# Causal attention on one core: mask matmuls merged, and a unit's output scaled by ScalarE, VectorE and GpSimd in turn

## The chip, the cores and the metric

One core of a Trainium2 chip runs the whole program. The metric is device microseconds (us) of one execution. TensorE is called PE in the profile (PEld its weight loads), VectorE DVE, ScalarE ACT, GpSimd POOL; SP issues DMAs.

## The reference

Two transformer blocks follow each other on x of shape [2, 1024, 512]: attention and a LoRA mixture FFN, then attention and a FFN with 4-bit weights. The change touches attention alone, which both blocks have: 32 query heads of 16 columns, with 8 key and value heads in the first block and 32 in the second.

```python
scores = jnp.einsum('bkgqd,bkmd->bkgqm', qg, k) / np.sqrt(HEAD_DIM)
causal = jnp.tril(jnp.ones((s, s), dtype=bool))
scores = jnp.where(causal, scores, -jnp.inf)
attn = jax.nn.softmax(scores, axis=-1)
out = jnp.einsum('bkgqm,bkmd->bkgqd', attn, v)
...
scores = jnp.einsum('bnth,bnsh->bnts', q, k) * (1.0 / math.sqrt(h))
```

## The kernel before

`build` runs eight stages, one behind the other: projection, `attend`, output projection and FFN of the first block, then the same of the second. `attend` works in 16 units a block: 2 batch rows times 8 groups of 4 heads, a group as 2 pairs of heads that use the upper and lower half of PE's rows at once.

Scores are made twice. On the query side (entries "q") PE writes the scores of 128 queries against their keys to PSUM, with bf16 matmuls that add a large negative number above the diagonal (L722 for 128 columns and L725 for the last 64 of them), and DVE takes the row maximum (L868, L873). At the end of a unit's query entries DVE makes from these maxima the shift that the other side needs (`split`, L880 to L892), and SP carries it by DMA into the query stacks. On the key side (entries "k") PE writes scores with keys on the partitions and the shift already subtracted (L735), ACT takes the exponential to SBUF (L831), POOL clears what lies above the diagonal (L672), and PE multiplies by the values (L758), two key entries later. Of the values' 17 columns the last is ones, so the sum of the exponentials comes out beside the output. Each unit has 18 query and 18 key entries: 9 slots, times 2 pairs. A slot is 512 columns for each of two heads, cut into one or two segments; three of the nine query slots hold two segments that both end on a diagonal: 128 and 384 columns (twice), 256 and 256 (once).

When a unit's values are done, ACT copies the PSUM bank of the outputs to SBUF (`copy_out`, L821), PE transposes it in 8 pieces into a bank of the ring (`out_turn`, L766, the entry "o"), and DVE takes the reciprocal of the sums (L900) and multiplies the outputs by it into `units` (L904), both reading the bank.

The order is written out by `entries`: k0, q7 of the next unit, k1, q8, and so on; the output entry of the unit before stands behind k6 and q13; q17 stands behind k10, and q0 of the unit after that behind k11. Before the first unit an opening (`HEAD`) has 25 query entries alone. All entries share a ring of three PSUM tiles of two banks; `freed` makes PE wait, before it writes an entry, for the reader of the entry three places earlier:

```python
QUERY_SLOTS = [
    [(3, 0, 512)], [(0, 0, 128), (2, 0, 384)], [(1, 0, 256), (5, 512, 768)], [(4, 0, 512)], [(4, 512, 640), (6, 512, 896)],
...
sem = {"k": exp_done, "q": q_used, "o": out_scaled}[kind]
pe.wait_ge(sem, counted(w, (kind, i, ahead)))
```

On POOL, `mask` does a unit's diagonals and `stage` (L660) then copies the value rows of a later unit (128x136 elements in the first block, 128x544 in the second).

## Time and profile before

| | |
|---|---|
| median of 3 runs | 1892.51 us (1890.96 to 1895.24) |
| profiled execution | 1897.66 us, span 1895.9 us |
| mean granted clock of PE in it | 0.95 |
| PE busy | 1760.4 us, 93% |
| DVE busy | 1310.1 us, 69% |
| ACT busy | 919.6 us, 49% |
| POOL busy | 478.4 us, 25% |

The busy table is over eight stages with different limits; the attention blocks are the two stretches in which POOL's line of the 40 slices is low and even. What the change is worth has to be read from them, unit by unit: which engine is full there, and where the full one waits.

### The profile page before, as it was taken

How to read it: one execution, taken by the hardware profiler on the slowest of the kernel's cores; microseconds unless marked ns; L12 is line 12 of the kernel's file. 1: busy time of each engine (PE TensorE's matmuls, PEld its weight loads, DVE VectorE, ACT ScalarE, POOL GpSimd, SP SyncE). 2: the span in 40 equal slices, each digit the busy share in tenths (PEclk: the TensorE clock that was granted, in tenths of full speed). 3: DMA queues.
4: the chain of work that ended last, by engine and by line, in shares of the span. 5: the costliest groups of instructions: out<-in, count | busy, mean ns of one | idle time of the engine just before them, and what ended most of it. 6: DMA issues, size and time to landing. Idle time of an engine off the chain costs nothing. (4 is left out here: it accounts for less than half of the span.)

```text
span 1895.9 us, 35232 instructions
## 1 busy us (share of the span) xinstructions
PE 1760.4 (93%) x13696; PEld 1001.4 (53%) x13696; DVE 1310.1 (69%) x2152; ACT 919.6 (49%) x1154; POOL 478.4 (25%) x851
## 2 busy tenths in 40 slices
PE   6979999999999798899989999999987499999997
PEld 3544454454444454344444444455443278888886
DVE  5678999989943555455588999899919866545454
ACT  3205777777784343211126777777763333434332
POOL 4311222222221211433312222222226552000000
PEclk9977999999999899899959999999999699999999
DMA  8351233322300000225603455444234231000000
GB/s 324 127 126 24 39 49 53 55 44 39 54 4 1 0 1 0 78 89 136 174 2 52 57 70 70 61 57 62 36 96 117 55 78 39 23 1 23 1 23 23
DMA packets 57891, 112.04 MB, mean 59 GB/s; under 512 B 19687, under 2 KB 20727, under 8 KB 57224
## 3 DMA queue, kind: packets, MB, share of 16 engines
q1 hardware_dynamic: 54104, 98.81, 25.6%
q0 software_dynamic: 2048, 9.51, 1.7%
q8 instruction: 106, 1.74, 0.4%
q10 hardware_dynamic: 1584, 1.57, 0.2%
q14 instruction: 49, 0.40, 0.1%
HBM read 77.36 MB, written 32.51 MB: 58 GB/s over the span
## 5 line engine op out<-in xcount | busy, mean ns | idle before, releaser
L831 ACT ACTIVATE att_probs<-banks 128x1024 f32<-128x1024 f32 x576 | 587.5, 1026 | 297.0 <-PE banks L735 296.9
L873 DVE TENSOR_REDUCE att_chunk_max<-banks 128x2 f32<-128x1024 f32 (+2 forms) x640 | 628.7, 1010 | 68.2 <-PE banks L725 30.0
L672 POOL TENSOR_SCALAR_AFFINE_SELECT att_probs<-att_probs 128x256 f32<-128x256 f32 x512 | 199.6, 408 | 676.6 <-ACT att_probs L831 676.6
L758 PE MATMUL banks<-att_probs,att_v_unit 128*17 128x256 f32 (+1 forms) x5120 | 366.4, 368 | 0.9 <-POOL att_probs L672 0.3
L715 PE MATMUL banks<-att_k_stack,att_q_stack 48*128 48x512 f32 (+3 forms) x1536 | 312.8, 418 | 18.1 <-DVE att_chunk_max L873 9.2
L735 PE MATMUL banks<-att_q_stack,att_k_stack 50*128 50x512 f32 (+3 forms) x1536 | 294.6, 421 | 9.0 <-DVE att_chunk_max L873 6.9
L735 PEld LDWEIGHTS banks<-att_q_stack,att_k_stack 50*128 50x128 f32 x1536 | 132.2, 189 | 245.5 <-issue 176.8
L439 PE MATMUL banks<-proj_xT,w_front 128*128 128x512 f32 x416 | 186.8, 602 | 5.8 <-ACT proj_xT L234 5.8
L715 PEld LDWEIGHTS banks<-att_k_stack,att_q_stack 48*128 48x128 f32 x1536 | 155.8, 199 | 61.0 <-DVE att_chunk_max L873 18.5
L758 PEld LDWEIGHTS banks<-att_probs,att_v_unit 128*17 128x17 f32 x5120 | 91.5, 96 | 98.4 <-issue 71.9
L1533 PE MATMUL banks<-ffn_x_high,ffn_w_high 128*128 128x512 f32 (+1 forms) x352 | 139.2, 395 | 2.7 <-DVE ffn_x_low L1593 1.5
L1533 PE MATMUL banks<-ffn_x_low,ffn_w_high 128*128 128x512 f32 (+1 forms) x352 | 137.9, 392 | 0.0
L1533 PE MATMUL banks<-ffn_x_high,ffn_w_low 128*128 128x512 f32 (+1 forms) x352 | 137.7, 391 | 0.0
L1071 PE MATMUL banks<-w_o,out_xT 128*128 128x512 f32 x256 | 123.8, 630 | 11.3 <-ACT out_xT L234 11.3
L439 PEld LDWEIGHTS banks<-proj_xT,w_front 128*128 128x128 f32 x416 | 79.0, 193 | 101.3 <-issue 97.3
L413 ACT ACTIVATE units<-banks 128x128 f32<-128x128 f32 (+3 forms) x32 | 14.1, 440 | 228.0 <-PE banks L452 222.9
L722 PE MATMUL banks<-mask_q,pick 64*128 64x128 bf16 x1024 | 124.6, 239 | 0.0
L378 POOL TENSOR_TENSOR proj_straight<-proj_straight,proj_swapped 128x512 f32<-128x512 f32 x52 | 84.2, 1620 | 157.3 <-DVE proj_swapped L481 157.3
L1587 DVE TENSOR_TENSOR ffn_down_low<-w_down,ffn_down_high 128x512 fp32r<-128x512 f32 (+1 forms) x44 | 30.5, 694 | 127.5 <-ACT ffn_down_high L1464 127.5
L477 DVE TENSOR_TENSOR proj_straight<-banks,proj_cos 128x512 f32<-128x512 f32 x52 | 36.0, 692 | 113.6 <-PE banks L439 113.6
L968 POOL TENSOR_TENSOR ffn_tail_rstd<-ffn_tail_var,minus_half 128x1 f32<-128x1 f32 x32 | 20.8, 649 | 359.0 <-DVE ffn_tail_minus_mean L960 359.0
L725 PE MATMUL banks<-mask_q,pick 64*128 64x64 bf16 x1024 | 102.9, 197 | 0.0
(145 smaller groups left out, 2278.9 us busy)
## 6 DMA issues: line engine op xcount, KB each, us to landing
att_q_stack<-q_parts SPq DMA_DIRECT2D x192, 128.0 KB, 4.8
q_parts<-proj_parts SPq DMA_DIRECT2D x32, 512.0 KB, 3.3
att_k_stack<-k_parts SPq DMA_DIRECT2D x96, 128.0 KB, 6.4
k_parts<-proj_parts SPq DMA_DIRECT2D x20, 512.0 KB, 2.7
att_k_stack<-k_parts SPq DMA_DIRECT2D x96, 64.0 KB, 4.5
gate_up_room<-in_qweight_gu SPq DMA_DIRECT2D x8, 688.0 KB, 5.3
x<-in_x SPq DMA_DIRECT2D x4, 1024.0 KB, 10.9
out<-x SPq DMA_DIRECT2D x16, 256.0 KB, 2.1
```

Source lines behind the costliest of these rows:

```text
L378: pool.tensor_tensor(straight[i][:, :], straight[i][:, :], swapped[i][:, :], ALU.add).then_inc(rotated, 1)
L439: mm = nc.tensor.matmul(bank[:, :], wt[:, kt, col * P:(col + 1) * P], r["xT"][:, kt, :], start=(kt == 0), stop=(kt == KT - 1))
L672: pool.affine_select(out=block, in_=block, compare_op=ALU.is_ge, fill=0.0, base=0, pattern=[[0, 2], [1, P]], channel_multiplier=-1).then_i ...
L715: mm = nc.tensor.matmul(banks[:, e, at:at + b - a], q_stack[slot][rows, p, qt * P:(qt + 1) * P], k_stack[slot][rows, p % KP, a:b], start=T ...
L722: nc.tensor.matmul(banks[:, e, end - P:end], k.pick[rows, HR:HR + P], k.mask_q[rows, :], start=False, stop=False)
L725: mm = nc.tensor.matmul(banks[:, e, end - HR:end], k.pick[rows, 0:P], k.mask_q[rows, 0:HR], start=False, stop=True)
L735: mm = nc.tensor.matmul(banks[:, e, at:at + b - a], k_stack[slot][rows, p % KP, kb * P:(kb + 1) * P], q_stack[slot][rows, p, a:b], start=T ...
L758: mm = nc.tensor.matmul(out_bank[h][32 * j:32 * j + VW, a - h * 512:b - h * 512], v_unit[slot][:, kb, j % GV, :], probs[(base + s) % PROB_ ...
L831: nc.scalar.activation(probs[(c * NS + s) % PROB_SETS][p][:, :, :], ring[(begin + pos) % RING][:, :, :], ACT.Exp, scale=1 / HD ** 0.5).the ...
L873: r = nc.vector.reduce_max(tile[:, 2 * p:2 * p + 2, to:to + 1], banks[:, :, at:at + b - a], AX.X)
L1071: mm = nc.tensor.matmul(tail["banks"][t % tail["depth"]][:, :], r["xT"][:, kt, t * P:(t + 1) * P], w["o"][:, kt, :], start=(kt == 0), stop ...
L1533: mm = nc.tensor.matmul(bank[0:rows, :], weight[n % 2][:, kt, g, 0:rows], column[c % 2][:, kt, :], start=(kt == 0 and i == 0), stop=(kt == ...
```

## The change

Masks. A query entry's score segments come first, both of them (L741 after the change), and the masks of two diagonals are then written by one pair of matmuls with a two-part output (L748, 2x128 columns, and L751, 2x64) instead of a pair for each segment. `masked_columns` gives the view of the bank. Entries with one diagonal keep their instructions.

Output. ACT copies the transposed bank to a new SBUF tile `moved` (L855), at the output entry's place in ACT's order; this copy is what frees the bank. DVE's reciprocal reads the tile (L937), four entries further on. POOL multiplies (L682), behind the last mask of the unit and ahead of the value copy (L675 now). Behind the last unit of a block the three follow each other.

```diff
--- before.py
+++ after.py
@@ -552,6 +552,14 @@
     return out
 
 
+def masked_columns(bank, ends, back, width):
+
+    if len(ends) == 1:
+        return bank[:, ends[0] - back:ends[0] - back + width].unsqueeze(1)
+    step = ends[1] - ends[0]
+    return bank[:, :].rearrange("p (n w) -> p n w", w=P)[:, (ends[0] - P) // P:ends[1] // P:step // P, P - back:P - back + width]
+
+
 def parts_of(segs):
 
     out = []
@@ -583,12 +591,14 @@
         max_turned = sb("max_turned", [P, 2, 32], F32)
         sums = sb("out_and_sums", [P, SEQ], F32)
         recip = sb("recip", [P, TPB, GH], F32)
+        moved = sb("out_rows", [P, TPB * GH, VW], F32)
         shift_loaded = [sem(f"shift_loaded{i}") for i in range(SETS)]
         v_staged, exp_passed, diagonals_masked = sem("v_staged"), sem("exp_passed"), sem("diagonals_masked")
         banks_cleared = sem("banks_cleared")
         k_scores_ready, exp_done, pv_done = sem("k_scores_ready"), sem("exp_done"), sem("pv_done")
         q_scores_ready, max_done, q_used = sem("q_scores_ready"), sem("max_done"), sem("q_used")
         split_chain, max_ready, shift_stored = sem("split_chain"), sem("max_ready"), sem("shift_stored")
+        out_moved = sem("out_moved")
         out_copied, out_turned, recip_done, out_scaled = sem("out_copied"), sem("out_turned"), sem("recip_done"), sem("out_scaled")
         ring, out_bank = k.banks[0:RING], k.bank[6:8]
 
@@ -607,6 +617,11 @@
 
         HEAD = [("q", i % NQ, i // NQ + 1) for i in range(NQ + LEAD)]
         NORMAL, FIRST = entries(1, True), entries(0, False)
+
+        def invert_at(order):
+
+            out = [pos for pos, entry in enumerate(order) if entry[0] == "o"]
+            return min(out[0] + 4, len(order) - 1) if out else None
 
         def start_of(v):
 
@@ -659,6 +674,13 @@
                 src = units[:, bass.ds(u, 1), 0:TPB * GV * VW].rearrange("p a (t g e) -> p (a t) g e", t=TPB, g=GV)
                 pool.tensor_copy(v_unit[slot][:, :, :, :], src).then_inc(v_staged, 1)
 
+            def scale(v):
+
+                pool.wait_ge(recip_done, v + 1)
+                dst = units[:, bass.ds(v, 1), 0:TPB * HP].rearrange("p a (n d) -> p (a n) d", d=HD)
+                by = recip[:, :, :].rearrange("p t j -> p (t j)").unsqueeze(2).broadcast_to([P, GH * TPB, HD])
+                pool.tensor_tensor(dst, moved[:, :, 0:HD], by, ALU.mult).then_inc(out_scaled, 1)
+
             def mask(v, base):
 
                 for s in DIAGONAL:
@@ -671,6 +693,8 @@
                             block = tile[:, :, at:at + P]
                             pool.affine_select(out=block, in_=block, compare_op=ALU.is_ge, fill=0.0, base=0,
                                                pattern=[[0, 2], [1, P]], channel_multiplier=-1).then_inc(diagonals_masked, 1)
+                if not first(v):
+                    scale(v - 1)
 
             for u in range(2):
                 stage(u, u)
@@ -684,6 +708,7 @@
                 mask(v, v * NS)
                 if v + 2 < UNITS:
                     stage(v + 2, (v + 2) % SETS)
+            scale(UNITS - 1)
 
         MASKS_TO = [sum(PAIRS * sum(kb * P == a for kb, a, _ in KEY_SLOTS[t]) for t in range(s + 1)) for s in range(NS)]
 
@@ -698,7 +723,7 @@
             if pos < RING and before is None:
                 return
             (kind, i, ahead), w = (order[pos - RING], v) if pos >= RING else (before[pos - RING], v - 1)
-            sem = {"k": exp_done, "q": q_used, "o": out_scaled}[kind]
+            sem = {"k": exp_done, "q": q_used, "o": out_moved}[kind]
             pe.wait_ge(sem, counted(w, (kind, i, ahead)))
 
         @block.tensor
@@ -708,21 +733,22 @@
                 s, p = divmod(i, PAIRS)
                 if i == 0:
                     pe.wait_ge(stacks_loaded[slot], LOADS * (turn + 1))
-                for qt, a, b, at in placed(QUERY_SLOTS[s]):
-                    diagonal = b == (qt + 1) * P
+                segs = placed(QUERY_SLOTS[s])
+                ends = [at + b - a for qt, a, b, at in segs if b == (qt + 1) * P]
+                for n, (qt, a, b, at) in enumerate(segs):
                     for e in range(2):
                         rows = slice(e * HR, e * HR + SR)
                         mm = nc.tensor.matmul(banks[:, e, at:at + b - a], q_stack[slot][rows, p, qt * P:(qt + 1) * P],
-                                              k_stack[slot][rows, p % KP, a:b], start=True, stop=not diagonal)
-                    if not diagonal:
-                        continue
-                    end = at + b - a
+                                              k_stack[slot][rows, p % KP, a:b], start=(n == 0), stop=(n + 1 == len(segs) and not ends))
+                if ends:
+                    masks = lambda e, back, width: masked_columns(banks[:, e, :], ends, back, width)
+                    by = lambda rows, width: k.mask_q[rows, 0:width].unsqueeze(1).broadcast_to([HR, len(ends), width])
                     for e in range(2):
                         rows = slice(e * HR, (e + 1) * HR)
-                        nc.tensor.matmul(banks[:, e, end - P:end], k.pick[rows, HR:HR + P], k.mask_q[rows, :], start=False, stop=False)
+                        nc.tensor.matmul(masks(e, P, P), k.pick[rows, HR:HR + P], by(rows, P), start=False, stop=False)
                     for e in range(2):
                         rows = slice(e * HR, (e + 1) * HR)
-                        mm = nc.tensor.matmul(banks[:, e, end - HR:end], k.pick[rows, 0:P], k.mask_q[rows, 0:HR], start=False, stop=True)
+                        mm = nc.tensor.matmul(masks(e, HR, HR), k.pick[rows, 0:P], by(rows, HR), start=False, stop=True)
                 mm.then_inc(q_scores_ready, 1)
 
             def key(v, i, slot, turn, banks):
@@ -820,8 +846,18 @@
                     act.wait_ge(out_turned, v)
                 nc.scalar.activation(sums[:, h * 512:(h + 1) * 512], out_bank[h][:, :], ACT.Copy).then_inc(out_copied, 1)
 
+            def move_out(v, banks):
+
+                act.wait_ge(out_turned, v + 1)
+                if not first(v):
+                    act.wait_ge(out_scaled, v)
+                rows = banks[:, :, :].rearrange("p h (n e) -> p (h n) e", e=32)
+                nc.scalar.activation(moved[:, :, :], rows[:, :, 0:VW], ACT.Copy).then_inc(out_moved, 1)
+
             def act_unit(v, order, begin, c):
                 for pos, (kind, i, ahead) in enumerate(order):
+                    if kind == "o":
+                        move_out(v - 1, ring[(begin + pos) % RING])
                     if kind != "k":
                         continue
                     s, p = divmod(i, PAIRS)
@@ -846,6 +882,7 @@
                 act_unit(v, order, begin, v)
                 begin += len(order)
             copy_out(UNITS - 1, 1)
+            move_out(UNITS - 1, ring[begin % RING])
 
         @block.vector
         def _(dve):
@@ -892,24 +929,20 @@
                 nc.vector.transpose(max_turned[:, :, :].rearrange("p n r -> p (n r)"),
                                     max_cols[:, :, :, :].rearrange("p n j q -> p (n j q)").bitcast(F32)).then_inc(max_ready, 1)
 
-            def scale(v, banks):
-
-                rows = banks[:, :, :].rearrange("p h (n e) -> p (h n) e", e=32)
-                dve.wait_ge(out_turned, v + 1)
-                by = recip[:, :, :].rearrange("p t j -> p (t j)")
-                nc.vector.reciprocal(by, rows[:, :, HD]).then_inc(recip_done, 1)
-                dve.wait_ge(recip_done, v + 1)
-
-                dst = units[:, bass.ds(v, 1), 0:TPB * HP].rearrange("p a (n d) -> p (a n) d", d=HD)
-                nc.vector.tensor_tensor(dst, rows[:, :, 0:HD], by.unsqueeze(2).broadcast_to([P, GH * TPB, HD]), ALU.mult).then_inc(out_scaled, 1)
+            def invert(v):
+
+                dve.wait_ge(out_moved, v + 1)
+                if not first(v):
+                    dve.wait_ge(out_scaled, v)
+                nc.vector.reciprocal(recip[:, :, :].rearrange("p t j -> p (t j)"), moved[:, :, HD]).then_inc(recip_done, 1)
 
             def dve_unit(v, order, begin):
                 for pos, (kind, i, ahead) in enumerate(order):
                     banks = ring[(begin + pos) % RING]
                     if kind == "q":
                         query(v, i, ahead, banks)
-                    elif kind == "o":
-                        scale(v - 1, banks)
+                    if pos == invert_at(order):
+                        invert(v - 1)
 
             dve_unit(-1, HEAD, 0)
             dve_unit(0, FIRST, start_of(0))
@@ -922,7 +955,7 @@
                 order = entries(v, True)
                 dve_unit(v, order, begin)
                 begin += len(order)
-            scale(UNITS - 1, ring[begin % RING])
+            invert(UNITS - 1)
 
 
 def row_tail(k, ctx, name, banks):
```

PE, a query entry with segments of 128 and 384 columns and the values behind it, in a middle unit of the first block. `att_k_stack`, `att_q_stack` hold keys and queries, `pick` and `mask_q` the masks' factors. Before:

```order
L715 MATMUL banks<-att_k_stack,att_q_stack 128x128 x2
L722 MATMUL banks<-mask_q,pick 128x128 x2
L725 MATMUL banks<-mask_q,pick 128x64 x2
L715 MATMUL banks<-att_k_stack,att_q_stack 128x384 x2
L722 MATMUL banks<-mask_q,pick 128x128 x2
L725 MATMUL banks<-mask_q,pick 128x64 x2
L758 MATMUL banks<-att_probs_0,att_v_unit 17x256 x2
```

And after:

```order
L741 MATMUL banks<-att_k_stack,att_q_stack 128x128 x2
L741 MATMUL banks<-att_k_stack,att_q_stack 128x384 x2
L748 MATMUL banks<-mask_q,pick 128x2x128 x2
L751 MATMUL banks<-mask_q,pick 128x2x64 x2
L784 MATMUL banks<-att_probs_0,att_v_unit 17x256 x2
```

The first segment's masks moved behind the second segment, and are one instruction with those of the second.

DVE, from the middle of a unit's query entries to the next unit's first ones (q14 to q17 are the four rows of the reduction behind the multiply). Before:

```order
L873 TENSOR_REDUCE att_chunk_max<-banks 128x2 x10
L900 RECIPROCAL att_recip<-banks 128x32
L904 TENSOR_TENSOR units<-banks,att_recip 128x512
L873 TENSOR_REDUCE att_chunk_max<-banks 128x2 x4
L883 TENSOR_TENSOR att_chunk_max<-att_chunk_max 128x4x4
L885 TENSOR_SCALAR att_max_cols<-att_chunk_max 128x32
L887 SCALAR_TENSOR_TENSOR att_max_cols<-att_chunk_max,att_max_cols 128x32
L892 STREAM_TRANSPOSE att_max_turned<-att_max_cols 128x64
L873 TENSOR_REDUCE att_chunk_max<-banks 128x2 x6
```

And after:

```order
L910 TENSOR_REDUCE att_chunk_max<-banks 128x2 x12
L937 RECIPROCAL att_recip<-att_out_rows 128x32
L910 TENSOR_REDUCE att_chunk_max<-banks 128x2 x2
L920 TENSOR_TENSOR att_chunk_max<-att_chunk_max 128x4x4
L922 TENSOR_SCALAR att_max_cols<-att_chunk_max 128x32
L924 SCALAR_TENSOR_TENSOR att_max_cols<-att_chunk_max,att_max_cols 128x32
L929 STREAM_TRANSPOSE att_max_turned<-att_max_cols 128x64
L910 TENSOR_REDUCE att_chunk_max<-banks 128x2 x6
```

The reciprocal moved two reductions back, and the multiply is gone.

POOL, from the last masks of a unit (`att_probs` holds the exponentials) to the first of the next. Before:

```order
L672 AFFINE_SELECT att_probs_0<-att_probs_0 128x2x128 x2
L672 AFFINE_SELECT att_probs_1<-att_probs_1 128x2x128 x2
L660 COPY att_v_unit<-units 128x136
L672 AFFINE_SELECT att_probs_0<-att_probs_0 128x2x128
L672 AFFINE_SELECT att_probs_1<-att_probs_1 128x2x128
```

And after:

```order
L694 AFFINE_SELECT att_probs_0<-att_probs_0 128x2x128 x2
L694 AFFINE_SELECT att_probs_1<-att_probs_1 128x2x128 x2
L682 TENSOR_TENSOR units<-att_out_rows,att_recip 128x512
L675 COPY att_v_unit<-units 128x136
L694 AFFINE_SELECT att_probs_0<-att_probs_0 128x2x128
L694 AFFINE_SELECT att_probs_1<-att_probs_1 128x2x128
```

The multiply stands where the value copy stood, and the copy behind it.

## Rows read from the trace of the kernel before

**Rows 1.** Windows: one unit of the second block, then part of the first's opening: us, busy.
```profile
1181.23:1207.82 26.59, 26.24 (x332) 13.21 (x331) 24.00 (x29) 19.23 (x20) 6.81 (x18) 1.00 0.50 63
130.00:150.00 20.00, 15.97 (x112) 9.17 (x110) 19.75 (x26) 0.00 (x0) 0.00 (x0) 0.50 0.10 13
```

**Rows 2.** Timeline of PE: start us, us, engine, line, operation, idle before and releaser.
```profile
1190.10 0.50 PE L735 MATMUL banks<-att_q_stack,att_k_stack 50*128 50x512 f32 x2 [0.24 <-DVE att_chunk_max L873]
1190.44 0.23 PE L715 MATMUL banks<-att_k_stack,att_q_stack 48*128 48x128 f32 x2
...
1191.06 0.63 PE L758 MATMUL banks<-att_probs,att_v_unit 128*17 128x256 f32 x8
...
1193.47 0.28 PE L715 MATMUL banks<-att_k_stack,att_q_stack 48*128 48x256 f32 x2
...
1194.09 0.63 PE L758 MATMUL banks<-att_probs,att_v_unit 128*17 128x256 f32 x8
```

**Rows 3.** Timeline of all engines at a query entry with one diagonal.
```profile
1184.58 0.19 PEld L715 LDWEIGHTS banks<-att_k_stack,att_q_stack 48*128 48x128 f32 x2
...
1184.92 0.23 PE L722 MATMUL banks<-mask_q,pick 64*128 64x128 bf16 x2
...
1185.11 0.41 PE L758 MATMUL banks<-att_probs,att_v_unit 128*17 128x256 f32 x4
```

**Rows 4.** The chain that ended last, one piece of the second FFN: start us, us.
```profile
1534.49 5.44 PE banks L1533 x24
```

**Rows 5.** Timeline of DVE from the output's scaling to the split.
```profile
1181.23 0.36 DVE L900 RECIPROCAL att_recip<-banks 128x32 f32<-128x32 f32 x1
1181.62 0.69 DVE L904 TENSOR_TENSOR units<-banks,att_recip 128x512 f32<-128x512 f32 x1
1182.45 1.23 DVE L873 TENSOR_REDUCE att_chunk_max<-banks 128x2 f32<-128x1024 f32 x1
1183.85 1.23 DVE L873 TENSOR_REDUCE att_chunk_max<-banks 128x2 f32<-128x1024 f32 x1 [0.17 <-PE banks L715]
1185.23 2.56 DVE L873 TENSOR_REDUCE att_chunk_max<-banks 128x2 f32<-128x1024 f32 x2 [0.15 <-PE banks L725]
1187.82 0.18 DVE L883 TENSOR_TENSOR att_chunk_max<-att_chunk_max 128x16 f32<-128x16 f32 x1
1188.03 0.18 DVE L885 TENSOR_SCALAR att_max_cols<-att_chunk_max 128x32 fp32r<-128x32 f32 x1
1188.25 0.19 DVE L887 SCALAR_TENSOR_TENSOR att_max_cols<-att_chunk_max,att_max_cols 128x32 fp32r<-128x32 f32 x1
...
1188.82 3.64 DVE L873 TENSOR_REDUCE att_chunk_max<-banks 128x2 f32<-128x1024 f32 x4
```

**Rows 6.** Timeline of ACT, the exponential behind the transposes.
```profile
1182.22 1.03 ACT L831 ACTIVATE att_probs<-banks 128x1024 f32<-128x1024 f32 x1 [1.40 <-PE banks L735]
```

**Rows 7.** Timeline of POOL, then its group for the first block: mean ns of one.
```profile
1186.74 0.64 POOL L660 COPY att_v_unit<-units 128x544 f32<-128x544 f32 x1
...
L660 POOL COPY att_v_unit<-units 128x136 f32<-128x136 f32 x16 | 4.7, 298 | 4.6 <-POOLq L303 4.6
```

**Rows 8.** Timeline of POOL and DVE in the second output stage.
```profile
1428.22 3.10 POOL L1344 TENSOR_TENSOR w_gate_up<-w_gate_up,w_front 128x1376 f32<-128x1376 f32 x1 [3.94 <-DVE w_gate_up L1384]
...
1429.12 0.15 DVE L959 TENSOR_SCALAR out_tail_var<-out_tail_mv 128x1 f32<-128x1 f32 x1
...
1429.25 2.62 DVE L987 TENSOR_TENSOR x<-x,out_tail_rows 128x512 f32<-128x512 f32 x1
...
1431.28 0.99 POOL L968 TENSOR_TENSOR out_tail_rstd<-out_tail_var,minus_half 128x1 f32<-128x1 f32 x1
```

**Rows 9.** By line: durations ns min/median/max; then the page's group of L378.
```profile
L1344 POOL TENSOR_TENSOR w_down<-w_down,down_scales x11: 1288/1292/1302, 1525.4 to 1603.9; 128x512 f32<-128x512 f32 x10, 96x512 f32<-96x512 f32 x1
...
L378 POOL TENSOR_TENSOR proj_straight<-proj_straight,proj_swapped 128x512 f32<-128x512 f32 x52 | 84.2, 1620 | 157.3 <-DVE proj_swapped L481 157.3
```

**Rows 10.** Timeline of PE, the last transposes of the second block.
```profile
1402.49 1.07 PE L766 MATMUL banks<-ident,att_out_and_sums 128*128 128x128 f32 x8 [0.81 <-ACT att_out_and_sums L821]
```

## The prediction, made before the changed kernel ran

> **What bounds the kernel now.** I read the busy table first, then windows by stage, then the timeline of one unit in the second attention block engine by engine. A unit there takes 26.59 us, of which TensorE is busy 26.24, VectorE 24.00, ScalarE 19.23 and GpSimd 6.81 [rows 1]: TensorE's stream is the clock of the block, and whatever shortens an engine beside it is worth only the places where TensorE waits for that engine. There is one such place that matters. After the last query slot of a unit (q17) VectorE makes four short instructions (the split, L883 to L892) and only then reduces q0 of the next unit; the key entry k13 needs the bank that this reduce frees, and starts at 1190.10 with 0.24 us of idle TensorE before it, released by the row maximum [rows 2]. The reduce of q0 began at 1188.82 and takes 1.23 us [rows 5], so it ended at 1190.05: at k13 a delay of VectorE goes to the end one for one. The other exception is the opening of each block, 25 query entries with no keys between them, where VectorE is busy 19.75 of 20.00 us, with TensorE's granted clock at 0.50, its lower level (1.2 GHz) [rows 1]; TensorE's savings are worth nothing there. No row tells whether the change moves the moment at which that clock rises to 2.4 GHz; I take it as unmoved.
>
> **The merged masks.** A query entry whose slot holds two diagonals now takes 0.62 us of TensorE from its first score to the first value matmul, in both forms: 128 and 384 columns from 1190.44 to 1191.06, 256 and 256 from 1193.47 to 1194.09 [rows 2]. After the change the second segment's weights load while the first segment runs, and the masks come once. From the start of a weight load to the start of the masks behind a 512-column segment is 0.34 us (1184.58 to 1184.92), and from the masks to the values 0.19 (1184.92 to 1185.11) [rows 3]. A column costs 5.44/24/512 us in a long run of 512-column matmuls [rows 4], so 128 columns are 0.057 and 192 are 0.085. The new entry is then 0.34 - 0.057 + 0.19 + 0.085 = 0.56 for 128/384 (load and 384 columns, then masks of one and a half times 128 columns more), a gain of 0.06; and 0.34 - 0.114 + 0.275 = 0.50 for 256/256, a gain of 0.116. A block has 96 such entries, 10 of them in its opening; of the other 86, 58 are 128/384 and 28 are 256/256. For two blocks: 116 x 0.06 + 56 x 0.116 = **13.5 us gained**. The bounds: 0 if the second load is not hidden after all (it hides behind the first masks now), and 172 x 0.116 = 20 if both forms gain alike. A loss is a rival below. I take 13.5, since the 0.34 is of the same load and engine.
>
> **The multiply that leaves VectorE.** The reciprocal (0.36) and the multiply (0.69) go from 1181.23 to 1182.31, but the next reduce starts only at 1182.45 [rows 5], when its scores are there: taking them away frees nothing that TensorE waits for. Gain 0. The bank of the output is now freed by ScalarE's copy instead; 1024 columns cost ScalarE 1.03, so 544 cost between half of that and all of it, and ScalarE sits idle 1.40 us ahead of that exponential [rows 6]. Cost 0; without that cover it would be 0.55 to 1.03 a unit. The reciprocal, now from SBUF, stands behind q15's reduce, which ends at 1185.08, and ahead of q16's, which starts at 1185.23 and runs into q17's and the split without a gap [rows 5]: 0.36 into a gap of 0.15 is at most 0.21 of delay, and less as q16 waits for the masks there; I take 0.04 at the split.
>
> **The multiply that comes to GpSimd.** It starts when the last diagonal is masked, where the copy of the value rows starts now, at 1186.74 [rows 7]. A GpSimd multiply of 128x512 by a second SBUF operand takes 1.29 in one line (eleven times within 1.288 to 1.302) and 1.62 in the mean in another [rows 9]; I take 1.29, the steadier row, so it ends at 1188.03, and the copy of the value rows follows, 0.64 in the second block and 0.30 in the first [rows 7]. The split runs at 1187.82 to 1188.44. Does GpSimd hold VectorE? In the trace a VectorE addition of 128x512 with two SBUF operands took 2.62 from 1429.25, where the multiply of that size at 1181.62 took 0.69 [rows 5], while a GpSimd multiply ran from 1428.22 to 1431.32, and GpSimd's next small operation was held in turn (0.99 us); a VectorE instruction with one SBUF operand went through in 0.15 at 1429.12 [rows 8]. VectorE's held addition ended at 1431.87, 0.55 behind GpSimd, so it got going some 0.14 before GpSimd's recorded end. In the split, L883 and L887 have two SBUF operands. L883 would then get in at about 1187.89 instead of 1187.82, L885 follows at once, and L887 meets the value copy: in the second block till 1188.67 - 0.14 = 1188.53 instead of 1188.25, a slip of 0.28, and in the first till 1188.33 - 0.14, that is 0.08 with L883's delay. These take in the 0.04. Thirteen units a block have q0 behind a multiply: 13 x (0.28 + 0.08) = **4.7 us lost**. Ends: 26 x 0.04 = 1 if nothing is held, and 26 x 0.71 more if the multiply takes 2.0.
> A third way lies between: L885, one operand, but 32 columns where the instruction at 1429.12 had one, is held as well. Then it starts at 1188.53 (1188.19 in the first block), L887 0.22 after it as now, and the slip is 0.50 and 0.16: 13 x 0.66 = 8.6 lost, which makes the whole 1890.4. The Trainium skill ("SBUF — State Buffer", Who interferes with whom) has this as a rule: a VectorE tensor_scalar in a two-port mode fully blocks against a GpSimd instruction. No run shows it so far; the row at 1429.12 speaks against it as far as one column can.
>
> **The end of a block.** After the last transposes, 1402.49 + 1.07 = 1403.56 [rows 10], come now a reciprocal and a multiply, 1.1 us [rows 5]. After the change: copy 0.6, reciprocal 0.36, GpSimd multiply 1.29 and two more handoffs of about 0.1: 2.5. Nothing covers it, **1.4 x 2 = 2.8 us lost** (4.1 if the multiply takes 2.0).
>
> **The sum.** -13.5 + 4.7 + 2.8 = -6.0 us. The profiled execution took 1897.66 us (span 1895.9), and would take 1891.7; it lies 5.15 above the median of the runs, 1892.51, so against that: **1886.5 us**. About 0.2% (3.8 us) is what a measurement can tell from no change.
>
> **Rivals.**
> - GpSimd doesn't hold the split. For: L885 and the transpose have one SBUF operand, and the tensors of the split are tiny. Against: the row at 1429.25. Then 1 is lost in place of 4.7: 1882.8. Chance 0.20.
> - The second segment's weights are not hidden, so merging gives nothing: they load behind the first segment's masks now. Against: in the 0.34 the load is already counted once in full. 4.7 + 2.8 = 7.5 slower: 1900.0. Chance 0.13.
> - The other side by one mechanism: GpSimd's multiply is long, since it reads 16 of each 17 elements of a row and one factor 16 times over, which neither priced row does. Every 0.1 us beyond 1.29 holds L883 by as much, 2.6 us in 26 units. At 1.52 the change gives nothing, from 1.67 on it is slower by over 0.2%, and at 2.0 it is 12.5 worse than before with the units alone: 1905. For: the other GpSimd row's 1.62 mean. Against: its eleven sister rows. Chance 0.13.
> - The masks, written to two separate pieces of a bank at once, run at half rate: 384 columns more time an entry, 0.17, in 172 entries 29.2: 1915.7, slower. No matmul here writes such an output, so no row excludes it; none shows it either. The Trainium skill ("PSUM — Partial Sum Buffer", Specifications) says that any non-contiguous access pattern slows matmuls significantly. Chance 0.06.
> - L885 is held as well: 1890.4 by the sum above. Chance 0.12.
>
> **How the numbers follow.** The forecast itself has 0.36. Of it I give 0.30 to faster, 0.05 to within 0.2% and 0.01 to slower, as its terms are uncertain by some 4 us together; of a held L885 0.03, 0.08 and 0.01; of no hold 0.19, 0.01 and 0; of masks that give nothing 0, 0.02 and 0.11; of a long multiply 0, 0.07 and 0.06; of slow masks 0, 0 and 0.06. Sums: faster 0.52, same 0.23, slower 0.25. The range goes from 1879 (no hold, and masks that gain 17 rather than 13.5) to 1901 (masks that give nothing, or a multiply of 1.85); it leaves out the slow masks, the longest multiplies and the best masks, under 0.2 together. The cases that make it faster have a range of their own, 1879 to 1888.
>
> **What would show it.** In the changed kernel's profile: entries with two diagonals 0.56 and 0.50 us from first score to values; GpSimd's multiply 1.29 and beginning where the value copy began; L924 (the old L887) behind the value copy in the second block; idle time before k13 grown from 0.24 to about 0.5 there; a unit of about 26.4 us in the second block (26.59 - 4 x 0.06 - 2 x 0.116 + 0.28); 2.5 us from the last transpose to the last multiply. A multiply over 1.5 us, or merged masks over 0.4 us, would make the forecast wrong; so would ScalarE's copy delaying an exponential, which no term here has.

## The result and the profile after

The changed kernel took 1887.4 us in the median of 20 runs (1884.92 to 1899.37), the kernel before 1895.04 in the runs beside them (1890.04 to 1912.49). The ratio of that comparison is 0.9946, with a 95% interval of 0.9927 to 0.9965 (the two medians alone give 0.996). Timed anew with five rounds it was 0.9954 (0.9939 to 0.9969). The mean granted clock differs from one execution to another (0.943 to 0.956 in one comparison, with over 18 us between such runs of the kernel before), so single numbers are compared below between runs of like mean clock.

What the change itself does is seen better in one unit. Windows of the changed kernel, a unit of the first block and one of the second. As in [rows 1], a line has the window, its length, the busy time of PE, PEld, DVE, ACT and POOL (with the number of instructions), the granted clock, the busy share of the DMA engines, and GB/s:

```profile
322.34:348.59 26.25, 25.82 (x305) 12.84 (x305) 23.16 (x28) 19.84 (x22) 7.52 (x18) 1.00 0.35 49
1169.16:1195.75 26.59, 25.81 (x304) 12.84 (x304) 23.51 (x28) 19.84 (x22) 7.86 (x18) 1.00 0.50 62
```

A unit of the first block went from 26.58 us (from its transposes to those of the next) to 26.25. One of the second did not move: 26.59 before [rows 1] and after, though PE is busy 25.81 in it where it was 26.24. So the masks save the same in both blocks, and in the second something takes all of it back. PE's timeline in the second block says what:

```profile
1178.11 0.23 PE L748 MATMUL banks<-mask_q,pick 64*128 64x128 bf16 x2
1178.17 0.19 PE L751 MATMUL banks<-mask_q,pick 64*128 64x64 bf16 x2
...
1179.60 0.50 PE L761 MATMUL banks<-att_q_stack,att_k_stack 50*128 50x512 f32 x2 [0.68 <-DVE att_chunk_max L910]
1179.94 0.45 PE L741 MATMUL banks<-att_k_stack,att_q_stack 48*128 48x128 f32 x4
1180.23 0.28 PE L748 MATMUL banks<-mask_q,pick 64*128 64x256 bf16 x2
1180.35 0.22 PE L751 MATMUL banks<-mask_q,pick 64*128 64x128 bf16 x2
1180.50 0.63 PE L784 MATMUL banks<-att_probs,att_v_unit 128*17 128x256 f32 x8
...
1182.85 0.40 PE L741 MATMUL banks<-att_k_stack,att_q_stack 48*128 48x256 f32 x4
...
1183.37 0.63 PE L784 MATMUL banks<-att_probs,att_v_unit 128*17 128x256 f32 x8
```

The entry with segments of 128 and 384 columns takes 0.56 us from the first score (1179.94) to the first value matmul (1180.50), the one of 256 and 256 takes 0.52 (1182.85 to 1183.37); both were 0.62 [rows 2]. Two pieces of 128 columns take 0.12 (1180.23 to 1180.35) where one takes 0.06 (1178.11 to 1178.17): merged masks run at the plain rate. And k13 now waits 0.68 us for q0's reduction, not 0.24 [rows 2]. The split's instructions, L883, L885 and L887 before, are L920, L922 and L924 now, and a few lines off in the runs further down. DVE and POOL in the same unit:

```profile
1174.05 0.34 DVE L937 RECIPROCAL att_recip<-att_out_rows 128x32 f32<-128x32 f32 x1
1174.31 2.54 DVE L910 TENSOR_REDUCE att_chunk_max<-banks 128x2 f32<-128x1024 f32 x2
1176.88 0.61 DVE L920 TENSOR_TENSOR att_chunk_max<-att_chunk_max 128x16 f32<-128x16 f32 x1
1177.53 0.18 DVE L922 TENSOR_SCALAR att_max_cols<-att_chunk_max 128x32 fp32r<-128x32 f32 x1
1177.74 0.19 DVE L924 SCALAR_TENSOR_TENSOR att_max_cols<-att_chunk_max,att_max_cols 128x32 fp32r<-128x32 f32 x1
...
1178.32 3.58 DVE L910 TENSOR_REDUCE att_chunk_max<-banks 128x2 f32<-128x1024 f32 x4
```

```profile
1175.09 0.77 POOL L694 TENSOR_SCALAR_AFFINE_SELECT att_probs<-att_probs 128x256 f32<-128x256 f32 x2 [0.63 <-ACT att_probs L867]
1175.82 1.06 POOL L682 TENSOR_TENSOR units<-att_out_rows,att_recip 128x512 f32<-128x512 f32 x1
1176.83 0.64 POOL L675 COPY att_v_unit<-units 128x544 f32<-128x544 f32 x1
```

The split's first instruction, L920, takes 0.61 us where it took 0.18 as L883 [rows 5]. POOL's multiply takes 1.06 and ends as the split begins; the value copy behind it runs from 1176.83 to 1177.47, and L920, whose row begins at 1176.88, is done 0.02 after it. The three that follow have their old durations. In the first block the copy takes 0.30, and L920 0.27. Over all 32 units (ns, min, median, max) the first and the second instruction take:

```profile
L920 DVE TENSOR_TENSOR att_chunk_max<-att_chunk_max x32: 174/275/610, 144.8 to 1363.0; 128x16 f32<-128x16 f32 x32
...
L922 DVE TENSOR_SCALAR att_max_cols<-att_chunk_max x32: 181/182/550, 145.0 to 1363.2; 128x32 fp32r<-128x32 f32 x32
```

The reciprocal (0.34) fits ahead of q16's reduce, which starts 5.15 us after the unit's transposes begin (5.14 before); the split starts 7.72 after them (7.73 before). ACT's copy stands in idle time:

```profile
1170.29 0.62 ACT L855 ACTIVATE att_out_rows<-banks 128x544 f32<-128x544 f32 x1 [0.40 <-PE banks L792]
1171.29 1.03 ACT L867 ACTIVATE att_probs<-banks 128x1024 f32<-128x1024 f32 x1 [0.38 <-PE banks L761]
```

The exponential behind it still waits 0.38 for PE, of 1.40 before [rows 6]. At the end of the second block, in the changed kernel and (last line) the first instruction of the next stage in the kernel before:

```profile
1391.66 1.06 PE L792 MATMUL banks<-ident,att_out_and_sums 128*128 128x128 f32 x8 [0.81 <-ACT att_out_and_sums L847]
1392.77 0.62 ACT L855 ACTIVATE att_out_rows<-banks 128x544 f32<-128x544 f32 x1 [1.25 <-PE banks L792]
1393.42 0.35 DVE L937 RECIPROCAL att_recip<-att_out_rows 128x32 f32<-128x32 f32 x1 [14.81 <-ACT att_out_rows L855]
1393.86 1.05 POOL L682 TENSOR_TENSOR units<-att_out_rows,att_recip 128x512 f32<-128x512 f32 x1 [10.29 <-DVE att_recip L937]
...
1395.78 0.63 ACT L1068 ACTIVATE out_rows<-units 128x512 f32<-128x512 f32 x1 [2.39 <-PEq L150]
```

```profile
1405.95 0.63 ACT L1035 ACTIVATE out_rows<-units 128x512 f32<-128x512 f32 x1 [3.60 <-PEq L150]
```

From the last transposes to the next stage's first copy it is 4.12 us now, and was 3.46 (1405.95 less 1402.49 [rows 10]); in the first block 4.14 and 3.03.

### The profile page after: what moved, and what is told of

The parts are those of the page before. It is cut to its first block and busy times, and to the rows that moved or that the text cites. A ratio compares the mean times of both kernels' runs of the same rounds, so it can differ in the third digit from the quotient of the medians.

```text
span 1885.5 us, 33788 instructions
## 1 busy us (share of the span) xinstructions
PE 1742.2 (92%) x12928; PEld 984.0 (52%) x12928; DVE 1288.3 (68%) x2120; ACT 939.7 (50%) x1186; POOL 510.6 (27%) x883
## 5 line engine op out<-in xcount | busy, mean ns | idle before, releaser
L910 DVE TENSOR_REDUCE att_chunk_max<-banks 128x2 f32<-128x1024 f32 (+2 forms) x640 | 626.5, 1008 | 83.0 <-PE banks L741 53.7
L741 PE MATMUL banks<-att_k_stack,att_q_stack 48*128 48x512 f32 (+3 forms) x1536 | 279.4, 402 | 19.0 <-DVE att_chunk_max L910 9.7
L741 PEld LDWEIGHTS banks<-att_k_stack,att_q_stack 48*128 48x128 f32 x1536 | 145.6, 197 | 69.9 <-DVE att_chunk_max L910 25.1
L378 POOL TENSOR_TENSOR proj_straight<-proj_straight,proj_swapped 128x512 f32<-128x512 f32 x52 | 84.2, 1620 | 158.8 <-DVE proj_swapped L481 158.8
L748 PE MATMUL banks<-mask_q,pick 64*128 64x256 bf16 (+1 forms) x640 | 88.9, 274 | 0.0
L1530 ACT ACTIVATE ffn_hidden<-banks 128x512 f32<-128x512 f32 (+1 forms) x44 | 26.3, 597 | 125.5 <-PE banks L1566 125.3
```

Of the source, the lines that this page charges most:

```text
L378: pool.tensor_tensor(straight[i][:, :], straight[i][:, :], swapped[i][:, :], ALU.add).then_inc(rotated, 1)
L741: mm = nc.tensor.matmul(banks[:, e, at:at + b - a], q_stack[slot][rows, p, qt * P:(qt + 1) * P], k_stack[slot][rows, p % KP, a:b], start=( ...
L748: nc.tensor.matmul(masks(e, P, P), k.pick[rows, HR:HR + P], by(rows, P), start=False, stop=False)
L910: r = nc.vector.reduce_max(tile[:, 2 * p:2 * p + 2, to:to + 1], banks[:, :, at:at + b - a], AX.X)
```

## Experiments

Theory A: the masks give 0.43 us a unit in both blocks, and GpSimd's work beside the split takes 0.10 and 0.43 back by holding VectorE. The rivals stand with each run.

**Masks alone (e1, and again e10).** These have the part of the change in `query`, on the kernel before; the scaling is as before.

```diff
-                for qt, a, b, at in placed(QUERY_SLOTS[s]):
+                for n, (qt, a, b, at) in enumerate(segs):
...
+                        nc.tensor.matmul(masks(e, P, P), k.pick[rows, HR:HR + P], by(rows, P), start=False, stop=False)
...
                     elif kind == "o":
                         scale(v - 1, banks)
```

> Only the masks are merged; the output is scaled by VectorE from PSUM as before. Theory A (the merged masks are the whole gain of the units, and the moved multiply costs what k13 waits longer): entries with two diagonals 0.56 and 0.52 us as in the changed kernel, k13 waits 0.24 again, a unit takes 26.59 - 4 x 0.06 - 2 x 0.10 = 26.15 in both blocks (the change has 26.25 and 26.59), the end of a block is as before, and the whole is some 13 us faster than before, ratio 0.993. Theory B (VectorE's relief carries part of the first block's gain): the first block's units come out above 26.25.

Windows of a unit in each block:

```profile
321.30:347.46 26.16, 25.84 (x304) 12.84 (x304) 23.94 (x29) 19.20 (x21) 6.49 (x17) 1.00 0.35 50
1113.24:1139.40 26.16, 25.82 (x305) 12.85 (x305) 23.96 (x29) 19.23 (x21) 6.83 (x17) 1.00 0.51 64
```

A unit takes 26.16 in both, and the ratio is 0.9914 (0.9884 to 0.9943). VectorE has its old work again and is busy 23.95, and nothing is lost by it: theory B is out. (One unit of the second block took 27.05, with 0.74 of idle PE ahead of a mask matmul that the profile puts down to "issue". Such a stop, of 0.46 to 0.82, stands once in the second block of e3, e4, e5, e6, e8 and e10 too, and in neither profile of the kernel before; its cause is open.)

> Only the masks merged, timed beside the change on one chip. By the units 26 x (0.10 and 0.43, in the mean 0.27) and the ends of the blocks, 1.8, it is 8 to 9 us faster than the change at equal mean granted clock, and 13 to 14 faster than before. Theory B of the clock (the merged masks make the late rise rarer): few runs below 0.952 here too.

The ratio was 0.9928 (0.9902 to 0.9954), beside 0.9954 for the change on the same chip. At a mean clock of 0.956 the masks alone took 1876.47 to 1877.29 in the two comparisons and the kernel before 1889.55 to 1890.77: some 13 us.

**The move alone (e2).** This is the rest of the change, with the old masks; two parts of its edit to the kernel before:

```diff
-            sem = {"k": exp_done, "q": q_used, "o": out_scaled}[kind]
+            sem = {"k": exp_done, "q": q_used, "o": out_moved}[kind]
...
+                if not first(v):
+                    scale(v - 1)
```

> Only the output's scaling moves (ScalarE copies, VectorE inverts, GpSimd multiplies); the masks are as before. Theory A (GpSimd's value copy, pushed into the split, holds its first instruction): units of 26.58 + 0.10 = 26.68 in the first block and 26.59 + 0.43 = 27.02 in the second, last multiply of a block 1.1 later, in all 13 x 0.53 + 2.1 = 9 us slower than before, ratio 1.005. Theory B (VectorE's relief pays for it): units of 26.6 in both, ratio 1.000.

```profile
323.07:349.75 26.68, 26.25 (x329) 13.24 (x329) 23.25 (x28) 19.87 (x22) 7.51 (x18) 1.00 0.34 49
1123.96:1150.99 27.03, 26.25 (x328) 13.21 (x328) 23.59 (x27) 19.77 (x22) 7.85 (x18) 1.00 0.50 67
```

Units took 26.68 and 27.03, as theory A has it; in the second block k13 waits 0.67. The comparison as a whole tells no difference, 1.0017 (0.9991 to 1.0043), and the expected 1.005 lies outside its interval: the kernel before ran with a lower mean clock in most of its runs. At 0.955 and above the medians of this comparison are 1898.6 and 1891.2, so the move is 7.4 us slower (expected 9).

**The value copy elsewhere (e3).** This is the change, with the copy behind the first masks of slot 3 (lines from its edit to the changed kernel):

```diff
+                        if (s, p) == (3, 0) and copy is not None:
+                            stage(*copy)
                 if not first(v):
                     scale(v - 1)
...
-                    mask(three * SETS + 1 + i, (1 + i) * NS)
-                    stage(three * SETS + SETS + i, i)
+                    mask(three * SETS + 1 + i, (1 + i) * NS, (three * SETS + SETS + i, i))
```

> The change, but GpSimd copies the value rows earlier in the unit, behind the first masks of slot 3, so that only the multiply stands near the split. Theory A (the copy is what holds the split): the split's first instruction takes 0.18, k13 waits 0.25, units of 26.15 in both blocks, ratio to before 0.994. Theory B (the multiply holds it): units as in the change, 26.25 and 26.59, ratio 0.996.

The split's first instruction over all 32 units (ns, min, median, max):

```profile
L918 DVE TENSOR_TENSOR att_chunk_max<-att_chunk_max x32: 174/176/179, 144.5 to 1364.4; 128x16 f32<-128x16 f32 x32
```

It takes 0.18 everywhere, units take 26.17 and 26.18, and the ratio is 0.9909 (0.9878 to 0.9939). The multiply stands where it stood in the change and holds nothing, as it ends when the split begins. It is the copy that holds.

**The multiply elsewhere (e4).** This is the change, with `invert_at` at the output entry and the multiply behind the first masks of slot 3:

```diff
-            return min(out[0] + 4, len(order) - 1) if out else None
+            return out[0] if out else None
...
+                        if (s, p) == (3, 0) and not first(v):
+                            scale(v - 1)
-                if not first(v):
-                    scale(v - 1)
```

> The change, but VectorE inverts at the output entry's own place and GpSimd multiplies between the masks of slot 3 (some 1.2 us after ScalarE's copy), so that the value copy is back at its old place. Theory A: multiply from about 2.2 to 3.3 us after the transposes begin, the split unheld, units of 26.15 in both blocks, ratio 0.994. Theory B (the masks of slot 3's second pair come late behind the multiply, and PE's values wait for them): units above 26.25, with idle PE released by the masks.

```profile
1140.61 1.06 POOL L682 TENSOR_TENSOR units<-att_out_rows,att_recip 128x512 f32<-128x512 f32 x1 [0.56 <-DVE att_recip L937]
1141.70 0.77 POOL L694 TENSOR_SCALAR_AFFINE_SELECT att_probs<-att_probs 128x256 f32<-128x256 f32 x2
```

The multiply fits between the masks with 0.03 to spare, units take 26.16 in both blocks, and the ratio is 0.9908 (0.9872 to 0.9944). So both ways of keeping GpSimd off the split give back all that was lost in the units. What is left against e1 is the end of the blocks, 1.8 us longer as in the change: at 0.956 these two took 1879.26 to 1879.65, and e1 some 2.4 us less.

**The copy in halves (e5).** Is the split's second instruction, a tensor_scalar with one SBUF operand, held too?

```diff
-                pool.tensor_copy(v_unit[slot][:, :, :, :], src).then_inc(v_staged, 1)
+                for t in range(0, TPB, TPB // 2):
+                    pool.tensor_copy(v_unit[slot][:, t:t + TPB // 2, :, :], src[:, t:t + TPB // 2, :, :]).then_inc(v_staged, 1)
...
-                            pe.wait_ge(v_staged, v + 1)
+                            pe.wait_ge(v_staged, 2 * (v + 1))
```

> The change, with GpSimd's value copy cut into two of half the columns, so that a GpSimd instruction begins just when the held first instruction of the split is through. Theory A (GpSimd holds the split's second instruction too, a tensor_scalar with one SBUF operand, as one unit of the changed kernel has it with 0.55): second block, first instruction some 0.3, second some 0.35, the third near its place in the change, units near 26.59. Theory B (only instructions with two SBUF operands are held): first 0.3, second 0.18, k13 earlier by 0.3, units near 26.3.

This run and e6 to e8 are one execution each. POOL and DVE in a unit of the second block (the two halves stand as one row):

```profile
1043.18 1.06 POOL L683 TENSOR_TENSOR units<-att_out_rows,att_recip 128x512 f32<-128x512 f32 x1
...
1044.19 0.77 POOL L676 COPY att_v_unit<-units 128x272 f32<-128x272 f32 x2
...
1044.25 0.38 DVE L921 TENSOR_TENSOR att_chunk_max<-att_chunk_max 128x16 f32<-128x16 f32 x1
1044.66 0.33 DVE L923 TENSOR_SCALAR att_max_cols<-att_chunk_max 128x32 fp32r<-128x32 f32 x1
```

The first instruction is held till 1044.63, the second, L923, takes 0.33 and ends at 1044.99, 0.03 behind the second half (1044.19 + 0.77 = 1044.96). Unheld it takes 0.18, so theory A holds. Units took 26.5 in the second block and 26.2 in the first.

**The multiply twice (e6).** This makes the multiply as long as two, and gives a copy that comes after the split's first instruction has been held:

```diff
+        spare = sb("spare", [P, TPB * GH, HD], F32)
...
+                pool.tensor_tensor(spare[:, :, :], moved[:, :, 0:HD], by, ALU.mult)
                 pool.tensor_tensor(dst, moved[:, :, 0:HD], by, ALU.mult).then_inc(out_scaled, 1)
```

> The change, with GpSimd's multiply made twice (the first into a spare tile), to price a longer multiply. Theory A (the first instruction waits for the end of the second multiply, the second for the value copy): first 1.02, second 0.55 in the second block and 0.25 in the first, third 1.2 and 0.9 later than without a hold, units of 27.4 and 27.0. Theory B (the hold is bounded by one GpSimd instruction, as VectorE gets in between the two multiplies): first about 0.1 or not at all, units as in the change, 26.59 and 26.25.

```profile
1035.12 1.06 POOL L683 TENSOR_TENSOR att_spare<-att_out_rows,att_recip 128x512 f32<-128x512 f32 x1
...
1036.14 1.06 POOL L684 TENSOR_TENSOR units<-att_out_rows,att_recip 128x512 f32<-128x512 f32 x1
1036.19 1.05 DVE L922 TENSOR_TENSOR att_chunk_max<-att_chunk_max 128x16 f32<-128x16 f32 x1
...
1037.14 0.64 POOL L676 COPY att_v_unit<-units 128x544 f32<-128x544 f32 x1
1037.27 0.55 DVE L924 TENSOR_SCALAR att_max_cols<-att_chunk_max 128x32 fp32r<-128x32 f32 x1
...
1039.71 0.63 PE L763 MATMUL banks<-att_q_stack,att_k_stack 50*128 50x512 f32 x2 [1.47 <-DVE att_chunk_max L912]
```

The first takes 1.05, to the second multiply's end; the second takes 0.55, to the copy's end; then PE waits 1.47 at k13 (1.13 in the first block). In the units theory A holds. By the usual units, 27.07 and 27.40 instead of 26.25 and 26.59, that would cost 21 us, and the second multiply at the end of each block 1 more. The run took 56 us more than the change beside it (1942.4 and 1885.86). Windows show where the rest is (the third column from the end is the granted clock):

```profile
325.47:352.55 27.08, 25.84 (x305) 12.84 (x305) 23.98 (x28) 19.85 (x22) 8.51 (x19) 1.00 0.33 48
...
1039.00:1040.00 1.00, 0.29 (x2) 0.29 (x4) 1.00 (x2) 0.00 (x0) 0.00 (x0) 0.97 0.11 16
1040.00:1046.00 6.00, 6.00 (x46) 2.84 (x44) 3.37 (x5) 2.49 (x3) 0.00 (x0) 0.50 0.04 8
1261.81:1289.21 27.40, 25.84 (x304) 12.84 (x305) 24.34 (x28) 19.83 (x22) 8.85 (x19) 1.00 0.49 61
```

Behind that one wait PE was fully busy, and its granted clock was 0.50, the level of 1.2 GHz, until past 1046; the unit took 30.36. Seven of the 26 units of the steady stretch took 28.5 us or more in this way, the longest 38.13; behind the waits of the others the clock did not fall. In the steady units of the other eleven profiles, which have no such wait, the clock never fell.

**Both kernels again (e7, e8, e9).**

> The kernel before, unchanged, for a second profile. Theory A (the moment at which the granted clock rises in each attention block differs from execution to execution, and the 5.7 us that the second block's start is shorter in the changed kernel are no work of the change): units of 26.58 and 26.59 again, and the second block's clock rises nearer 40 us after the block's start than 53. Theory B (the old masks keep the clock low longer): 53 us again.

> The changed kernel, unchanged, for a second profile. Units of 26.25 and 26.59 by both theories. Theory A (the clock's rise is not the change's): the rise differs from the first profile (47 and 40 us after the start of the blocks) in one of the blocks by some us. Theory B: 47 and 40 again.

The units came out the same to 0.03 us, but for the stop under e1 in one unit of e8. The clock of the second block rose 40.6 us after its start in e7, not 53.7: windows of the kernel before, 40 to 50 and 50 to 60 us after the block's start (948.56) in its first profile, then 30 to 40 and 40 to 50 us after it (947.50) in the second:

```profile
988.56:998.56 10.00, 10.00 (x78) 4.58 (x72) 5.93 (x5) 4.49 (x5) 3.49 (x10) 0.50 0.00 0
998.56:1008.56 10.00, 10.00 (x124) 4.60 (x122) 7.59 (x12) 6.75 (x7) 0.56 (x1) 0.82 0.04 8
```

```profile
977.50:987.50 10.00, 9.66 (x66) 5.00 (x70) 7.17 (x9) 5.28 (x6) 2.75 (x7) 0.50 0.01 2
987.50:997.50 10.00, 10.00 (x132) 4.82 (x124) 8.81 (x11) 7.68 (x9) 4.05 (x10) 0.97 0.01 2
```

In e8 it rose 40.3 us after the start of the second block, and 43.1 after that of the first (47.1 in the first profile of the change, 49.5 and 40.8 in the kernel before; 63.8 in e3). The old masks reach 40.6 too, so theory B of e7, the same late rise each time, is out.

With rises that near each other, e7 and e8 can be split by stages. Windows from the first score of each block to the first copy of the next stage, in the kernel before (e7) and in the changed one (e8):

```profile
121.28:575.09 453.81, 437.61 (x5248) 220.46 (x5248) 384.89 (x452) 306.11 (x321) 103.40 (x272) 0.96 0.27 40
947.50:1399.62 452.12, 436.91 (x5248) 219.18 (x5248) 382.93 (x450) 305.98 (x320) 108.86 (x272) 0.96 0.38 49
```

```profile
119.81:570.29 450.48, 432.13 (x4864) 212.46 (x4864) 371.78 (x436) 315.99 (x336) 119.79 (x288) 0.95 0.28 41
941.76:1394.56 452.80, 430.70 (x4864) 211.37 (x4864) 373.98 (x434) 316.03 (x336) 125.26 (x288) 0.96 0.37 49
```

Attention is 2.6 us shorter in e8. The two executions differ by 7.3 us (1893.2 and 1885.86), so the other 4.7 lie in stages that have the same code in both kernels.

> The changed kernel again, timed anew. Theory A (the units and the ends of the blocks make -5.4 us, and what the first comparison showed beyond that, a ratio of 0.9946, came of more executions of the kernel before with a late rise of the clock): at equal mean granted clock (0.955 and above) again 5 to 6 us less than before, ratio wherever the clock puts it, 0.994 to 0.999. Theory B (the change itself makes the late rise rarer): few runs of the change below a mean clock of 0.952, and about half of those of the kernel before.

All 8 runs of the change had a mean clock of 0.954, and 10 of the 14 of the kernel before 0.951 or less, so theory B's sign came as well. The other four, at 0.955 and 0.956, have a median of 1891.2, the change 1885.7: 5.5 us, as theory A has it, though no run of the change reached 0.955.

## Why the prediction was right, and where its steps were not

The time lay near the forecast and the sign was right. Of the sum's terms the masks, the hold and the ends of the blocks were off, partly against each other, and what they make when they are put right is not what was measured: that the time came within 1 us of the forecast is partly luck.

- **Masks.** The forecast was 0.56 and 0.50 an entry, and 0.56 and 0.52 were measured. That is 0.43 a unit, and over 86 entries a block some 12.3 us, not 13.5. The rival of an exposed second load is out. So is the one of slow two-part writes: two pieces of 128 columns took 0.12, one took 0.06. The Trainium skill ("PSUM — Partial Sum Buffer", Specifications) has the rule that any non-contiguous access pattern slows matmuls significantly; for two runs of 128 contiguous columns these rows do not show it, and the measurement decides.
- **GpSimd's multiply.** The forecast was 1.29, and 1.06 was measured (1.055 to 1.064 in 32). The rival of a long multiply is out by that; e6, in its one execution, points to a price that was understated, as the clock added to it.
- **The hold.** This step failed in its place. The prediction let L883 slip in between the multiply and the copy, and the copy hold L887, for 0.28 and 0.08. As the multiply is shorter, the copy has begun when the split does, and holds its first instruction, for 0.43 and 0.10: 13 x 0.53 = 6.9 us, not 4.7 (e2, e3). The rival without a hold is out.
- **L885.** In the change it is held in a single unit, where it takes 0.55 and GpSimd's multiply started 0.3 late. e5 and e6 show it wherever a copy covers it, 0.33 and 0.55 where 0.18 is usual, against the single column of [rows 8]. The Trainium skill ("SBUF — State Buffer", Who interferes with whom) has a VectorE tensor_scalar in a two-port mode blocked for a whole GpSimd instruction. The durations agree with that, though no row shows in which mode L922 ran. The forecast's reading of [rows 8] for this instruction was wrong; it cost nothing only because L922 comes late behind the copy.
- **The reciprocal, ScalarE's copy, VectorE's relief.** They changed nothing in the units (e1 against e3). The 0.04 that the forecast gave the reciprocal did not come: the split starts 7.72 after the transposes, and 7.73 before.
- **End of a block.** The forecast was 1.4 each; by the start of the next stage it was 1.11 and 0.66.
- **The sum** of these is -12.3 + 6.9 + 1.8 = -3.6 us, less than the -6.0 of the forecast. Attention in e7 and e8 differs by 2.6, with the first block's clock rising 2.3 us later in e8, which costs about 1. Runs of like mean clock differ by 5.5; the some 2 us on top are not shown to come of the change. Outside attention the twelve profiles take 979.9 to 982.7 us, and 985.6 in e7, so the rest of the program varies by that much. The ratios, 8.7 and 10.2 us, hold more, as the kernel before had a low mean clock more often, which in the profiles goes with a late rise. The prediction took the clock's rise as unmoved. 23 of 36 runs of the kernel before, in two comparisons, had a mean clock under 0.952, and 2 of 28 of the change; but also 1 of 12 with the old masks in e2, 2 of 15 with the new masks alone, and 2 of 14 in e3 and e4. So neither the masks nor the move decides it by itself; why these programs differ from the kernel before stays open.

The best version is e1: 13 us faster than before and 8 faster than the change at like clock.

## What to carry to other kernels

Merging small matmuls over the pieces of a bank paid by the gaps between them, not by columns, as the entry writes as many as before: measure from the first instruction of the entry to the first behind it. Work moved to an idle engine also moves what is queued behind it: here the harm came from an old copy, pushed 1 us later into the four short instructions on which PE waits. Before moving work off an engine, look whether anyone waits for that engine at that place; here nobody did, and the move gained nothing in any version (e2, e3, e4).

## What the runs showed of the hardware

- A GpSimd copy holds a VectorE tensor_scalar of 128x32 with one SBUF operand, as it holds two-operand instructions: the held one ended 0.03 to 0.04 us after the copy (0.55 for 0.18, e6; 0.33, e5).
- Where VectorE waited for a GpSimd instruction and another GpSimd instruction stood behind that, VectorE got in first: in e6 L922 ended at 1037.24, 0.04 behind the multiply, and was not held by the copy that followed at once. Between the halves of the copy (e5) the same happened, with L921 done at 1044.63.
- Waits of PE of 1.13 and 1.47 us in each unit went with a loss far above their own length, as the granted clock fell to 0.50 behind some of them (e6, one execution: some 33 us beyond the waits and the longer ends of the blocks). In the change and in the kernel before, with waits of 0.68 and 0.24, it stayed at 1.00 in the steady units.
- The moment at which the clock rises from 0.50 to 1.00 was 40 to 64 us after the start of an attention block, and in the second block of one kernel 53.7 in one execution and 40.6 in another. From a block's start to its first transposes it took 71.96 us with the one and 67.00 with the other, and in the first block 77.24 with a rise at 63.8 (e3) and 68.80 at 42.7 (e4): each 10 us of delay cost about 4.
